# A graph kernel's last x chunk in pieces of 8, 4 and 2 columns, a one-pass lookup, and operands with PSUM homes

### What does this kernel compute?

```python
def layer0(x, src, dst):                       # x: 100000 x 32
    x_i, x_j = x[dst], x[src]
    h = relu(concat([x_i, x_j - x_i]) @ W1 + b1)   # 64 -> 64
    h = relu(h @ W2 + b2)                          # 64 -> 128
    h = relu(h @ W3 + b3)                          # 128 -> 64
    m = h @ W4 + b4                                # 64 -> 32
    s = segment_sum(m, dst)
    return s / maximum(segment_sum(1, dst), 1)

def layer1(x, src, dst, w):
    deg = segment_sum(w, dst)
    dinv = where(deg > 0, rsqrt(maximum(deg, 1e-12)), 0)
    w_hat = -dinv[dst] * w * dinv[src]
    prop = lambda v: segment_sum(w_hat[:, None] * v[src], dst)
    T1 = prop(x)
    T2 = 2 * prop(T1) - x
    return relu(x @ W[0] + T1 @ W[1] + T2 @ W[2] + b)

x = layernorm(x + layer0(x, src, dst))
return layernorm(x + layer1(x, src, dst, edge_weight))
```

### Which lines change?

The last chunk of the x stage runs as pieces of 4, 2 and 1 pairs (8, 4 and 2 columns), each with its own semaphore count, MLP pass, scan, normalisation and store; the scan state passes from piece to piece. The filler matmuls between the MLP layers of that chunk (`stay_awake`) are gone. The lookup's two passes per column (count of entries below or equal, and whether one is equal) become one, which sums the place of the equal entry; the table of differences is built so that only the last column of a node holds its number. In the last stage `joint`, `ndinv` and `n2dinv` are copied to PSUM, and the row sums and reciprocals of the norm live there. A copy of `rstd` per chunk (L1349) is dropped.

```diff
+    LAST = 2 * LOOPS - 1
+    ENDS = [4, 2, 1]
...
+        joint_ps = bank[0][:, 0:T]
+        nd_ps = bank[0][:, T:2 * T]
+        n2d_ps = nd2_ps
+        f_sum_ps = bank[2][:, 0:C]
+        f_rstd_ps = bank[2][:, C:2 * C]
...
+            for j in range(NE):
+                t0, t1 = LAST * C + E0[j], LAST * C + E0[j] + 2 * ENDS[j]
+                need(sp, v_y1, LAST + 1 + j)
+                sp.dma_start(y1_st[:, t0:t1, :], T1[:, t0:t1, :]).then_inc(s_y1, 16)
...
+            def x_chunk(c, s, end=False):
+                need(pool, a_idx, c - 1)
+                need(pool, a_xd, c - 1)
+                pool.sem_inc(p_begun)
+                for k in range(C):
+                    done = s_gend if end and k >= E0[2] else s_gx[s][k // (2 * PAIRS[0])]
+                    rows(s, x_ring[:, s, k, 0:D], x[:, :], di_ring, k, done)
+                    rows(s, x_ring[:, s, k, D:2 * D], x[:, :], si_ring, k, done)
+
+            with pool.Fori(0, LOOPS - 1) as i:
+                x_chunk(i * 2, 0)
+                x_chunk(i * 2 + 1, 1)
+            x_chunk(LAST - 1, 0)
+            x_chunk(LAST, 1, end=True)
...
+                    pool.wait_ge(s_y1, 16 * (LAST + NE))
...
-            def stay_awake():
-                for _ in range(IDLE_FILL):
-                    pe.matmul(dq_ps[:, 0:512], onerow[:, :], b_parts[:, :], start=True, stop=True)
-
-            for v in range(2):
-                mlp_T(LOOPS - 1, 2 * LOOPS - 1, v, 1)
-                stay_awake()
-                mlp_1(2 * LOOPS - 1, v)
-                stay_awake()
-                mlp_2(2 * LOOPS - 1, v)
-                stay_awake()
-                mlp_3(2 * LOOPS - 1, v)
-                stay_awake()
-                mlp_4(2 * LOOPS - 1, v)
+            for j in range(NE):
+                mlp_T_end(j)
+                mlp_1(LAST, j, ENDS)
+                mlp_2(LAST, j, ENDS)
+                mlp_3(LAST, j, ENDS)
+                mlp_4_end(j)
...
+            for j in range(NE):
+                x_T(LAST, j, ENDS)
+                if j == 0:
+                    deviate(LAST - 2)
+                keep_x_end(j)
+                relu_1(LAST, j, ENDS)
+                relu_2(LAST, j, ENDS)
+                relu_3(LAST, j, ENDS)
+                if j == 0:
+                    deviate(LAST - 1)
+            act.sem_inc(a_mk, 1)
+            for j in range(NE):
+                deviate_end(j)
...
+            dve.tensor_tensor_scan(place[:, :], ones[:, 0:T], ones[:, 0:T], 0.0, ALU.mult, ALU.add)
+            link(dve.tensor_scalar(row_up[:, T:T + 1], dst_x[:, 1:2], 1.0, None, ALU.add))
+            dve.tensor_tensor(last_up[:, :], row_up[:, 0:T], row_up[:, 1:T + 1], ALU.not_equal)
+            link(dve.tensor_tensor(last[:, :], dst1[:, 1:T + 1], dst1[:, 2:T + 2], ALU.not_equal))
+            dve.tensor_tensor(last_up[:, :], last_up[:, :], row_up[:, 0:T], ALU.mult)
+            link(dve.tensor_tensor(d_diff[:, :], last[:, :], dst1[:, 1:T + 1], ALU.mult))
             dve.wait_ge(p_id, 2)
             dve.tensor_copy(ident16[:, :], ident[:, :])
             dve.tensor_scalar(diag[:, :], ident[:, :], dst1[:, 1:2], 0.25, ALU.mult, ALU.mult).then_inc(v_diag, 1)
 
-            link(dve.tensor_tensor(d_diff[:, :], dst1[:, 1:T + 1], tmp[:, :], ALU.subtract))
+            link(dve.tensor_tensor(d_diff[:, :], d_diff[:, :], last_up[:, :], ALU.subtract))
...
-                    dve.tensor_scalar(hits[:, 2 * j, :], dq_ps[:, j * T:(j + 1) * T], src4[:, bass.ds(t, 1)], 0.0,
-                                      ALU.is_le, ALU.add, accum_out=below[:, bass.ds(t, 1)])
-                    ins = dve.tensor_scalar(hits[:, 2 * j + 1, :], dq_ps[:, j * T:(j + 1) * T], src4[:, bass.ds(t, 1)], 0.0,
-                                            ALU.is_equal, ALU.add, accum_out=same[:, bass.ds(t, 1)])
+                    ins = dve.scalar_tensor_tensor(out=hits[:, j, :], in0=dq_ps[:, j * T:(j + 1) * T],
+                                                   scalar=src4[:, bass.ds(t, 1)], in1=place[:, :], op0=ALU.is_equal,
+                                                   op1=ALU.mult, accum_out=below[:, bass.ds(t, 1)])
...
-                at.done(dve.tensor_scalar(rstd[:, cols], st[:, 6, 0:C], 1.0, None, ALU.mult))
...
+            def sum_messages_end(j):
+                n = 2 * ENDS[j]
+                before = sc_out[:, :, C] if j == 0 else out_end[j - 1][:, :, 2 * ENDS[j - 1]]
+                need(dve, t_m, LAST * 2 + j + 1)
+                dve.tensor_tensor(in_end[j][:, :, 1:n + 1],
+                                  m_end[j][:, 0:n * D].rearrange("p (t f) -> p f t", f=D),
+                                  b4r[:, :].rearrange("p (f o) -> p f o", o=1).broadcast_to([P, D, n]),
+                                  ALU.add).then_inc(v_m, 1)
+                at.link(dve.tensor_copy(in_end[j][:, :, 0], before))
+                need(dve, v_m, LAST + 1 + j)
+                ins = dve.tensor_tensor_scan(out_end[j].rearrange("p f t -> p (f t)"),
+                                             mk_end[j].rearrange("p f t -> p (f t)"),
+                                             in_end[j].rearrange("p f t -> p (f t)"), 0.0, ALU.mult, ALU.add)
+                if j < NE - 1:
+                    at.link(ins)
+                else:
+                    ins.then_inc(v_scan, 1)
+                    need(dve, v_scan, LAST + 1)
...
+            def make_y1_end(j):
+                n = 2 * ENDS[j]
+                dev = st[:, 6, C + E0[j]:C + E0[j] + n]
+                need(dve, a_sd, LAST + 1 + j)
+                at.link(dve.reciprocal(dev, dev))
+                at.link(scaled(X1[:, end_cols(j), :], X1[:, end_cols(j), :], dev, n))
+                dve.tensor_tensor(T1[:, end_cols(j), :], X1[:, end_cols(j), :], over_f(dinv[:, end_cols(j)], n),
+                                  ALU.mult).then_inc(v_y1, 1)
...
+            for j in range(NE - 1):
+                sum_messages_end(j)
+                add_mean_end(j)
+                centre_x1_end(j)
+                square_x1_end(j)
+                pick_old_end(j)
+            j = NE - 1
+            sum_messages_end(j)
             send_tails(1)
-            add_mean(LAST, at)
+            add_mean_end(j)
             carry_scan(1, at)
-            centre_x1(LAST, at)
+            centre_x1_end(j)
+            square_x1_end(j)
             carry_back(1, at)
-            square_x1(LAST, at)
+            pick_old_end(j)
             at.link(dve.tensor_reduce(st[:, 1, 0:1], car[:, 1, :], AX, ALU.add))
             at.link(dve.scalar_tensor_tensor(out=carc[:, :], in0=st[:, 1, 0:1].broadcast_to([P, D]),
                                              scalar=-1.0 / D, in1=car[:, 1, :], op0=ALU.mult, op1=ALU.add))
-            pick_old_row(LAST, at)
-            make_y1(LAST, at)
-
-            pick_old_sum(at)
-            at.seen()
             at.link(dve.scalar_tensor_tensor(out=j_new[:, :], in0=carc[:, :], scalar=j_scal[:, 0, :],
                                              in1=j_old[:, :], op0=ALU.mult, op1=ALU.add))
             at.link(dve.tensor_tensor(j_sq[:, :], j_new[:, :], j_new[:, :], ALU.mult))
             dve.tensor_reduce(j_rstd[:, :], j_sq[:, :], AX, ALU.add).then_inc(v_jss, 1)
+            for j in range(NE):
+                make_y1_end(j)
...
-                at.done(dve.tensor_tensor(Z[s][:, :, D:2 * D], S[:, cols, :], over_f(ndinv[:, cols], C), ALU.mult))
-                dve.tensor_tensor(Z[s][:, :, 2 * D:3 * D], T1[:, cols, :], over_f(n2dinv[:, cols], C),
+                at.done(dve.tensor_tensor(Z[s][:, :, D:2 * D], S[:, cols, :], over_f(nd_ps[:, cols], C), ALU.mult))
+                dve.tensor_tensor(Z[s][:, :, 2 * D:3 * D], T1[:, cols, :], over_f(n2d_ps[:, cols], C),
...
-                at.done(dve.tensor_tensor(picked[0], S[:, cols, :], over_f(joint[:, cols], C), ALU.mult))
-                at.link(dve.tensor_tensor(picked[1], T1[:, cols, :], over_f(joint[:, cols], C), ALU.mult))
+                at.done(dve.tensor_tensor(picked[0], S[:, cols, :], over_f(joint_ps[:, cols], C), ALU.mult))
...
-                norm_sum(at, cr, st[:, 6, :], C)
-                centre(cr, cr, st[:, 6, :], C).then_inc(v_fxc, 1)
+                norm_sum(at, cr, f_sum_ps, C)
+                centre(cr, cr, f_sum_ps, C).then_inc(v_fxc, 1)
...
-                invert(at, st[:, 7, :], st[:, 7, :], C)
+                invert(at, f_rstd_ps, st[:, 7, :], C)
...
+            at.done(dve.tensor_copy(joint_ps, joint[:, :]))
+            at.done(dve.tensor_copy(nd_ps, ndinv[:, :]))
+            at.link(dve.tensor_copy(n2d_ps, n2dinv[:, :]))
```

More of the change, by code:

```diff
@@ L51, in build @@
     UNITS = C // 2
+    LAST = 2 * LOOPS - 1
+    ENDS = [4, 2, 1]
+    NE = len(ENDS)
+    E0 = [2 * sum(ENDS[0:j]) for j in range(NE)]
+    assert sum(ENDS) == UNITS and ENDS[0] == PAIRS[0]
     C2 = 2 * C
@@ L58, in build @@
     FBANKS = [4, 4, 4, 2]
-    IDLE_FILL = 3
     BROWS = 96
@@ L104, in build @@
         below = sb("below", [P, T])
-        same = sb("same", [P, T])
```

(150 more changed lines are left out.)

### What did one profiled run look like?

How to read it: one execution, slowest core, us unless ns; L and a number is a source line. 1 busy time by engine, 2 the same in 40 slices (tenths; PEclk the granted TensorE clock), 3 DMA queues, 4 the chain that set the end, 5 groups by cost and what they waited for, 6 DMA issues and landing times.

```text
span 1314.9 us, 11956 instructions
## 1 busy us (share of the span) xinstructions
PE 541.9 (41%) x2429; PEld 398.4 (30%) x2429; DVE 804.5 (61%) x2057; ACT 308.3 (23%) x572; POOL 960.7 (73%) x994
## 2 busy tenths in 40 slices
PE   1476555555655556223332212223320567445500
PEld 0243333232333323222222212222220457344500
DVE  6786656666666665777777766777764464443420
ACT  0142222222222222222222212222222222111100
POOL 6777777777777774477777766777777777777775
PEclk9997767777776777666666656665665555555555
DMA  1210111111111110122222222212211000000000
GB/s 30 52 14 13 20 21 20 21 20 21 20 21 20 20 20 20 46 86 87 87 87 87 80 56 76 71 48 70 72 44 44 13 12 11 11 11 11 11 11 8
DMA packets 44282, 49.05 MB, mean 37 GB/s; under 512 B 20937, under 2 KB 40912, under 8 KB 44240
## 3 DMA queue, kind: packets, MB, share of 16 engines
q0 software_dynamic: 31488, 15.74, 8.0%
q1 hardware_dynamic: 12592, 32.82, 6.9%
q10 hardware_dynamic: 160, 0.10, 0.0%
HBM read 26.52 MB, written 22.52 MB: 37 GB/s over the span
## 4 chain that ended last, share of the span: by engine, by line
POOL 65%; issue 24%; PE 3%; DMA 3%; DVE 3%; ACT 0%; POOLq 0%; DVEq 0%; ACTq 0%
POOL x_ring L466 29%; POOL y_ring L466 24%; POOL out_dram L542 12%; DMA y_ring<-y_by_slot,si_ring 2%; PE bank L742 2%; DVE sc_in L1234 1%; PE bank L732 1%; DMA x_ring<-in_x_dram,si_ring 0%; DVE sc_out L1151 0%; DMA y_by_slot<-j_y,j_i 0%; PE bank L676 0%; DVE corr L1213 0%; DVE corr L1523 0%; DVE st L1218 0%; DVE st L1210 0%
## 5 line engine op out<-in xcount | busy, mean ns | idle before, releaser
L466 POOL DMA_INDIRECT y_ring<-y_by_slot,si_ring x392 | 370.7, 946 | 127.3 <-issue 125.4
L542 POOL DMA_INDIRECT out_dram<-o_ring,di_ring x196 | 199.1, 1016 | 61.1 <-issue 60.7
L466 POOL DMA_INDIRECT x_ring<-in_x_dram,di_ring x196 | 193.7, 988 | 60.6 <-issue 60.6
L466 POOL DMA_INDIRECT x_ring<-in_x_dram,si_ring x196 | 191.7, 978 | 59.7 <-issue 59.4
L1137 DVE TENSOR_SCALAR_CACHE_REDUCE hits<-bank,src 128x196 f32<-128x196 f32 x196 | 82.1, 419 | 153.4 <-PE bank L589 147.2
L696 PE MATMUL bank<-ident,x1d 128*128 128x128 f32 x196 | 42.2, 369 | 258.1 <-DVE x1d L1221 258.1
L696 PEld LDWEIGHTS bank<-ident,x1d 128*128 128x128 f32 x196 | 33.7, 195 | 261.3 <-issue 245.5
L742 PE MATMUL bank<-wf,ZT 128*128 128x32 f32 x392 | 87.9, 392 | 28.8 <-ACT ZT L973 28.8
L742 PEld LDWEIGHTS bank<-wf,ZT 128*128 128x128 f32 x392 | 88.1, 332 | 34.3 <-ACT ZT L973 34.3
L598 PE MATMUL bank<-ident,x_ring 128*128 128x128 f32 x98 | 26.8, 418 | 138.5 <-DMA x_ring<-in_x_dram,si_ring 134.5
L1139 DVE TENSOR_SCALAR_CACHE_REDUCE hits<-bank,src 128x196 f32<-128x196 f32 x196 | 81.9, 418 | 0.0
(11 more groups left out here) (240 smaller groups left out, 1330.9 us busy)
## 6 DMA issues: line engine op xcount, KB each, us to landing
xin<-in_x_dram SPq DMA_DIRECT2D x13, 960.0 KB
out_dram<-od SPq DMA_DIRECT2D x13, 960.0 KB
y_by_slot<-T SPq DMA_DIRECT2D x28, 224.0 KB, 2.0
y_ring<-y_by_slot,si_ring POOLq DMA_INDIRECT x392, 2.4
x_ring<-in_x_dram,di_ring POOLq DMA_INDIRECT x196, 2.4
x_ring<-in_x_dram,si_ring POOLq DMA_INDIRECT x196, 2.4
out_dram<-o_ring,di_ring POOLq DMA_INDIRECT x196, 2.1
brow<-in_L_gnn_b_dram SPq DMA_DIRECT2D x1, 192.0 KB
```

The costliest lines, as they stand in the source:

```text
L466: nc.gpsimd.indirect_dma_start(out=ring, out_offset=None, in_=table, in_offset=bass.IndirectOffsetOnAxis(ap=idx[:, s, k:k + 1], axis=0)).t ...
L542: nc.gpsimd.indirect_dma_start(out=out[:, :], out_offset=bass.IndirectOffsetOnAxis(ap=di_ring[:, s, k:k + 1], axis=0), in_=o_ring[:, s, k, ...
```

### How long did it take before?

| | us |
|---|---|
| median time of three runs | 1317.05 |
| profiled execution | 1316.75 |
| its span | 1314.9 |
| GpSimd busy (share of the span) | 960.7 (73%) |
| VectorE busy | 804.5 (61%) |
| TensorE matmul busy | 541.9 (41%) |
| ScalarE busy | 308.3 (23%) |
| x gathers (L466, x_ring) busy, 392 of them | 193.7 + 191.7 |
| y gathers (L466, y_ring) busy, 392 of them | 370.7 |
| output scatters (L542) busy, 196 of them (mean 1016 ns each) | 199.1 |

### What was expected?

The prediction took GpSimd, writing indirect-DMA descriptors back to back, to bound the kernel. From 1317.05 us it took 5.5 us for the seam and 7 us for the scatters, giving 1304.5 us, range 1301 to 1309.

### Did it help?

Faster: a run takes 0.93% less time than it did.

The changed kernel took 1304.42 us (median of four runs, 1301.33 to 1307.98), the kernel before 1316.88 us beside it: ratio 0.9907, 95% interval 0.9884 to 0.9929. The time lies where it was forecast, but the runs of the changed kernel lie further apart than those of before. The profiled execution took 1307.98 us, the slowest of the four; its gain over the profiled execution of before is 8.8 us.

The account below looks back on a forecast made before the run.

Parts of the forecast that it names:

- GpSimd sets the time: All three stages: GpSimd writes indirect-DMA descriptors back to back; time is won only at its standstills or overlong descriptor jobs.
- Scatters, 7 us: Output stage: PSUM homes bring nearly all 196 scatters from a mean 1.016 us to 0.98 us, 7 us.
- Seam, 5.5 us: After the x stage, where GpSimd idles 23.00 us: shorter last piece and less VectorE work, -5.5 us.
- VectorE's end after the last sums: Seam: VectorE works on 2 columns instead of 14, y1 tails and last store remain; 13.5 us become about 11.7 us.
- TensorE's chain from the last piece's turn to its sums: Seam: last piece with one pair instead of three and no filler between layers; 9.85 us become 6.0 us.
- The lost fillers lower TensorE's clock at most where nobody waits for it: TensorE without the filler matmuls: any lower clock falls where nobody waits for it; no time was put on it.
- One-pass lookup, 0 us: x stage: the one-pass lookup relieves VectorE only, which isn't the limit there; 0 us.
- the feared 30 us: Strongest way to the other side: lookup's new SBUF operand makes gathers wait, 30 us, giving 1335 us; chance of slower 0.03.
- the 0.15 us a pass: Wait of gathers beside the lookup's new SBUF operand, for each of 196 passes, in the case giving 1335 us.

Follow-up runs that it names:

- the last experiment: The changed kernel, unchanged, in six runs beside the kernel before, with a second profile: 1307.29 us (1302.77 to 1309.13), ratio 0.9918.

### Why the prediction came true, and which of its steps failed

The main cause of the gain is the PSUM homes, the small operands of VectorE's last stage moved to PSUM: 196 output scatters fell from a mean of 1016 ns to 983 ns, 6.5 us, and the kernel before with these homes alone took 1310.8 us instead of 1317.82 us. The rest comes mostly from the seam between the x stage and the first y stage, 3.5 us in one profiled execution and 7.1 us in another, and its size depends on TensorE's clock there. GpSimd's pause, from the start of the last x gather to the joint rows (those of nodes that span partitions), falls into three parts; "turn" is when TensorE starts on the last piece's columns:

| us | before | changed, execution of 1308.0 us | changed, execution of 1302.8 us | changed, with fillers put back |
|---|---|---|---|---|
| last x gather to the last piece's turn | 3.1 | 6.9 | 4.7 | 3.5 |
| turn to the last sums | 9.9 | 6.2 | 4.8 | 4.6 |
| last sums to the joint rows | 13.5 | 9.8 | 9.8 | 9.7 |
| whole pause | 26.4 | 22.9 | 19.4 | 17.8 |

No run takes the pieces alone; their share is read from these rows.

- **GpSimd sets the time, and only its pauses and its slow descriptor jobs (the indirect DMAs that it writes) count: right.** VectorE lost 60 us of busy time (804.5 to 744.5 us), and the kernel gained about 12 us.
- **Scatters, 7 us from operands in PSUM: right.** In the kernel before, 23 scatters beside VectorE operations with two SBUF operands took 1.05 to 1.45 us; beside the same operations with one operand in PSUM none took more than 1.01 us. The Trainium skill says this on the page "SBUF — State Buffer", section "Who interferes with whom": a VectorE instruction with two SBUF inputs contends with a GpSimd instruction that reads SBUF, one with a single SBUF input, outside the two-port modes, does not. The trace agrees, with 1.33 against 0.98 us; but 32 more scatters of the kernel before had such an operation beside them and kept 0.98 us.
- **Seam, 5.5 us (its terms, 3.85 and 1.8 us, add up to 5.65): between the two values that it has, but not by the parts that were forecast.** It was 3.5 us in one profile and 7.1 us in the other. VectorE's end after the last sums was to give 1.8 us and gave 3.7 us (13.5 to 9.8 us): this term was undersized. TensorE's chain from the last piece's turn to its sums was to take 6.0 us and took 6.2 and 4.8 us: right. But the forecast put at nothing a wait before that turn. The last columns lay ready and waited 3.9 us in one profile and 2.4 us in the other, because TensorE was still at the middle piece. So from the last gather to the last sums the first profile gained nothing (13.08 us, 12.96 us before) and the second 3.4 us.
- **"The lost fillers lower TensorE's clock at most where nobody waits for it": wrong, the step that failed.** The fillers are matmuls whose result nobody uses; the kernel before ran them between the MLP layers of the last chunk, and the change dropped them. The chunk's pieces follow each other on TensorE, so its clock bears on when the last one starts. Without fillers it was at 1.2 GHz from 509.5 to 517.0 us in one execution and at 2.4 GHz in the other, and the middle piece's second layer took 2.07 or 1.13 us. In the slower one the last two columns lay ready at 511.83 us and waited 3.9 us for TensorE. With the fillers put back into the pieces the clock stayed up (1.00 of full speed), that wait was 1.1 us, the last sums came 8.1 us after the last gather, and the kernel took 1301.7 us (ratio 0.988, against 0.9907 and 0.9918 without). The kernel before hadn't the full clock all through the seam either: 0.54 from 509.5 to 517.0 us, after TensorE had idled for 6 us, but 1.00 from 517 to 522 us, where the changed kernel's slower execution has 0.50.
- **One-pass lookup, 0 us: nearly right.** Its new SBUF operand lengthened no gather's mean, so the feared 30 us never came; no row shows the 0.15 us a pass that they were worked out from. Alone it made the kernel before 2.6 us faster (1315.2 against 1317.82 us). In its profile x gathers are 2.0 us shorter, which none of three profiles with the pieces shows. Where it goes in the whole change stays open.

So the time of 1304.42 us hits the forecast of 1304.5 us closely by luck: no run of the kernel lies between 1302.9 and 1306.1 us, and the median of four fell between its two groups. Six later runs had a median of 1307.29 us.

The Trainium skill, page "TensorE: Matmul & The Clock Gate", section "What's actually happening", says that the throttled clock is the default and activity releases it, and that the moment differs from run to run, since the watch doesn't start with the kernel. The trace agrees that the moment differs: two executions of one kernel, both at 0.50 of full clock from 494 to 502 us, had 0.50 and 0.99 from 509.5 to 517.0 us. Why it differs, no run here shows.

### What carries over to other kernels?

When GpSimd writes descriptors without a pause, look at what VectorE reads at that time: a small operand copied once into a free PSUM bank took the collisions out of 196 scatters, and VectorE's operations on it took no longer (0.61 against 0.62 us). Filler matmuls aren't idle weight merely because TensorE has slack on average: before they go, ask whether a short serial chain runs through TensorE where everybody waits. When a chunk is cut into pieces, the last piece's short chain counts from when the engine that they share is free, not from when its data arrives: here it waited 1.1 to 3.9 us.

### What was not expected of the hardware?

The same program, on the same data, took times of two groups some 5 us apart. A profile from each group differs in TensorE's clock in the middle of a chain of 64- to 512-column matmuls (0.50 and 0.99 of full speed from 509.5 to 517.0 us), and most of the time between the two profiles lies in that seam: 3.5 of 5.2 us. That the clock is what parts the eight executions without a profile is not shown. The kernel before showed no such gap: its eleven runs beside the last experiment spread from 1316.06 to 1320.08 us.
